# A fused attention and mixture-of-experts block: the order of every engine's attention steps, and of the window loop's loads, rewritten

### What is the reference?

```python
def reference(x, Wq, bq, Wk, bk, Wv, bv, Wo, bo, m, router_w, gate_up, down, sh_gate, sh_up, sh_down):
    # x is (4, 1024, 128) f32; 16 heads of 8
    h = layernorm(x)
    q, k, v = l2norm(proj(h, Wq, bq)), l2norm(proj(h, Wk, bk)), proj(h, Wv, bv)   # t / max(|t|, 1e-12)
    attn = einsum('bhid,bhjd->bhij', q, k) / 1024 ** sigmoid(m)                    # no softmax
    x = x + einsum('bhij,bhjd->bhid', attn, v).merge_heads() @ Wo + bo
    h = layernorm(x)
    logits = h @ router_w.T                       # 16 experts, the best one is taken
    s = sigmoid(max(logits))
    # each token goes to one expert e: rows scaled by s, F = 128
    gate, up = split((h * s) @ gate_up[e])
    routed = (up * silu(gate)) @ down[e]
    shared = silu(h @ sh_gate.T) * (h @ sh_up.T) @ sh_down.T     # width 512
    return x + shared + routed
```

### What does the change do?

The low parts of the turned rows (`hT[:, 1]`) are now made in place: the rows turned by TensorE are copied into the place of the low part as they are, and the subtraction writes over them once they have been used, for chunks 2 and 3 behind the scatters and for chunks 4 to 7 inside the expert loop. The casts of the weights stand first in ScalarE's step. Chunk s - 4 is ranked in step s instead of chunk s - 5, and its logits are taken ahead of its ranks in that step; the rows are turned a step sooner. The sums of squares get their lower bound on VectorE instead of an upper bound on their inverse on GpSimd. The two tables of windows (expert and row of each) are turned by TensorE into one row of one partition, and a group's four entries are read as one row. SyncE issues the loads of group q + 8 ahead of the store of group q, and ScalarE takes the scores of one group ahead instead of three.

```diff
+        with nc.sbuf_tensor("hT_whole", [P, 2, T], F32) as hT_whole:
+            pass
         hT = sb("hT", [P, 2, T], F32R)
...
+        def hT_raw(c):
+            return hT_whole[:, 1, Q * P * c:Q * P * c + Q * P]
...
         def of_windows(q, cells, engine, most):
-            return [table(cells[n:n + 1, 0:1], engine, most)[0] for n in windows(q)]
+            return table(cells[0:1, Q * q:Q * q + Q], engine, most)
...
# SyncE
             for q in range(NG):
+                if q + NQ < NG:
+                    sp.wait_ge(gT_mm, q + 1)
+                    load_windows(q + NQ)
                 sp.wait_ge(yg_rdy, q + 1)
                 n = windows(q)
                 sp.dma_start(y_tiles[:, n[0]:n[-1] + 1, :], yg[:, q % YRING, 0:len(n), :]).then_inc(y_st[q % YRING], 16)
-                if q + NQ < NG:
-                    sp.wait_ge(gT_mm, q + 1)
-                    load_windows(q + NQ)
...
# GpSimd
-                if kind == 1:
-                    g.tensor_scalar(rn[:, c % 2], rn[:, c % 2], 1e12, None, ALU.min).then_inc(rn_cap, 1)
-                pool.wait_ge(rn_cap, c + 1)
                 g.tensor_tensor(v, v, r, ALU.mult).then_inc(done, 1)
...
             def hT_lo(c):
                 pool.wait_ge(hT_hi_rdy, c + 1)
-                g.tensor_tensor(hT[:, 1, 512 * c:512 * c + 512], hT_raw[:, c % 2],
+                pool.wait_ge(log_mm, c + 1)
+                g.tensor_tensor(hT[:, 1, 512 * c:512 * c + 512], hT_raw(c),
                                 hT[:, 0, 512 * c:512 * c + 512].bitcast(F32), ALU.subtract).then_inc(hT_rdy, 1)
...
                     scale_heads(s - 1, 0, 0, q_rdy)
-                if live(s - 6):
-                    scatter(s - 6, 0)
-                if live(s - 4):
-                    hT_lo(s - 4)
-                if live(s - 6):
-                    scatter(s - 6, 1)
+                if live(s - 5):
+                    scatter(s - 5, 1)
                 if 1 <= s < 4:
                     weights_lo(s - 1)
                 if s in SPLIT_STEPS:
                     split_lo(SPLIT_STEPS.index(s))
-            scatter(3, 0)
-            hT_lo(5)
-            scatter(3, 1)
-            for c in range(4, NQ):
+                if s in (5, 6):
+                    hT_lo(s - 5)
+                if live(s - 4):
+                    scatter(s - 4, 0)
+            scatter(4, 1)
+            for c in range(5, NQ):
                 scatter(c, 0)
                 scatter(c, 1)
-            hT_lo(6)
-            hT_lo(7)
+            hT_lo(2)
+            hT_lo(3)
             for q in range(NG):
                 scale_rows(q)
+                if 5 <= q < 9:
+                    hT_lo(q - 1)
...
# ScalarE
             for s in range(NQ):
+                if 1 <= s < 4:
+                    weights_hi(s - 1)
+                if s in SPLIT_STEPS:
+                    split_hi(SPLIT_STEPS.index(s))
                 if live(s - 3):
                     take_x1(s - 3)
-                if live(s - 4):
-                    take_hT(s - 4)
                 square(s)
+                if live(s - 3):
+                    std(rs2, mv2, var2, std2, s - 3)
                 if live(s - 1):
                     qT_copy(s - 1)
                 if live(s - 4):
                     hT_hi(s - 4)
                 if live(s - 3):
-                    std(rs2, mv2, var2, std2, s - 3)
+                    norm_h(s - 3)
                 head_norms(s)
-                if live(s - 3):
-                    norm_h(s - 3)
+                if live(s - 1) and (s - 1) % 2:
+                    wb_copy((s - 1) // 2)
                 if live(s + 2):
                     std(rs1, mv1, var1, std1, s + 2)
-                if live(s - 1) and (s - 1) % 2:
-                    wb_copy((s - 1) // 2)
-                if 1 <= s < 4:
-                    weights_hi(s - 1)
-                if s in SPLIT_STEPS:
-                    split_hi(SPLIT_STEPS.index(s))
+                if live(s - 3):
+                    take_hT(s - 3)
...
             def x_hi_and_tanh(q):
                 if q == 0:
                     tanh_rows(0)
-                    tanh_rows(1)
-                    tanh_rows(2)
                 x_hi(q)
-                if q + 3 < NG:
-                    tanh_rows(q + 3)
+                if q + 1 < NG:
+                    tanh_rows(q + 1)
+                if 3 <= q < 7:
+                    hT_hi(q + 1)
...
# VectorE
+                dve.wait_ge(ss_done, c + 1)
+                v.tensor_scalar(ss[:, c % 2], ss[:, c % 2], 1e-24, None, ALU.max).then_inc(ssum, 1)
...
-                if live(s - 5):
-                    choose(s - 5)
+                if live(s - 3):
+                    x1_stats(s - 3)
+                if live(s - 4):
+                    choose(s - 4)
+                if live(s - 3):
+                    h_scales(s - 3)
+                head_sums(s)
                 if live(s - 1) and (s - 1) % 2:
                     mask_vk((s - 1) // 2)
-                if live(s - 3):
-                    x1_stats(s - 3)
-                head_sums(s)
-                if live(s - 5):
-                    place(s - 5)
-                if live(s - 3):
-                    h_scales(s - 3)
                 if live(s + 1):
                     x_scales(s + 1)
+                if live(s - 4):
+                    place(s - 4)
                 if live(s + 2):
                     x_stats(s + 2)
                 inv_norms(s)
...
             lo_shared(0, 0)
+            dve.wait_ge(win_mm, 1)
+            v.tensor_copy(win_row[:], ps_log[0:1, P:P + NG * Q])
+            v.tensor_copy(win_e[:], ps_log[0:1, 0:NG * Q]).then_inc(win_rdy, 1)
             act_shared(0, 2)
...
# TensorE
                 if live(s - 4):
-                    turn_h(s - 4)
+                    route(s - 4)
                 if live(s - 1):
                     v_by_k(s - 1)
                     turn_q(s - 1)
-                if live(s - 5):
-                    rank_tokens(s - 5)
-                if live(s - 1) and (s - 1) % 2:
-                    fold_wo((s - 1) // 2)
                 if live(s + 1):
                     project(s + 1)
                 if live(s - 4):
-                    route(s - 4)
+                    rank_tokens(s - 4)
+                if live(s - 1) and (s - 1) % 2:
+                    fold_wo((s - 1) // 2)
+                if live(s - 3):
+                    turn_h(s - 3)
...
-            gate_up_shared(0, 0)
-            gate_up_shared(0, 1)
             attend(5)
-            turn_h(4)
+            route(4)
             v_by_k(7)
             turn_q(7)
-            rank_tokens(3)
             fold_wo(3)
-            route(4)
+            rank_tokens(4)
             attend(6)
             turn_h(5)
-            rank_tokens(4)
             attend(7)
             route(5)
+            gate_up_shared(0, 0)
+            rank_tokens(5)
             turn_h(6)
             route(6)
-            rank_tokens(5)
+            gate_up_shared(0, 1)
             turn_h(7)
             rank_tokens(6)
             route(7)
...
             down_shared(0, 0)
+            pe.wait_ge(win_set, 1)
+            pe.wait_ge(rank_read, NQ + 1)
+            for n in range(2):
+                last = te.transpose(ps_log[0:1, P * n:P * n + P], win[:, n:n + 1], ident[:])
+            last.then_inc(win_mm, 1)
             gate_up_shared(0, 3)
```

More of the change, by code:

```diff
@@ L107, in build_block @@
         past_jump = sb("past_jump", [P, 1])
-        win_e = sb("win_e", [P, 1], I32)
-        win_row = sb("win_row", [P, 1], I32)
+        win = sb("win", [P, 2])
+        win_e = sb("win_e", [1, NG * Q], I32)
+        win_row = sb("win_row", [1, NG * Q], I32)
         gpos = sb("gpos", [P, NT], I32)
@@ L119, in build_block @@
             sq = sb_a("sq", [P, 2, Q, D])
-            hT_raw = sb_a("hT_raw", [P, 2, Q * P])
             qT = sb_a("qT", [P, RING, Q * P])
@@ L176, in build_block @@
         qkv_mm, qkv_sb, sq_done, ss_done = sem("qkv_mm"), sem("qkv_sb"), sem("sq_done"), sem("ss_done")
-        nrm, rn_rdy, rn_cap = sem("nrm"), sem("rn_rdy"), sem("rn_cap")
+        ssum, nrm, rn_rdy = sem("ssum"), sem("nrm"), sem("rn_rdy")
         v_rdy, q_rdy = sem("v_rdy"), sem("q_rdy")
@@ L186, in build_block @@
         scat = [sem("scat0"), sem("scat1")]
-        pad_rdy, pad_st, win_rdy, gpos_rdy = sem("pad_rdy"), sem("pad_st"), sem("win_rdy"), sem("gpos_rdy")
+        pad_rdy, pad_st, gpos_rdy = sem("pad_rdy"), sem("pad_st"), sem("gpos_rdy")
+        win_set, win_mm, win_rdy = sem("win_set"), sem("win_mm"), sem("win_rdy")
         s_gu_mm, s_silu, s_act_rdy, s_hi, s_spl_rdy, s_dn_mm = (
@@ L289, in load_windows @@
                     sp.dma_start(h_rows[:, n % NT, :], x_slots[bass.ds(rows[j], P), :]).then_inc(xg_ld[q % NQ], 16)
-            sp.wait_ge(win_rdy, 2)
+            sp.wait_ge(win_rdy, 1)
             sp.wait_ge(zero_st, 16)
@@ L467, in take_hT @@
                 act.wait_ge(hT_mm, c + 1)
[L468 to L471, removed]
```

(59 more changed lines are left out.)

### Where does the old version spend its time?

One profiled execution on the slowest core, in us unless ns is written; L12 is line 12 of the kernel. 1 busy time (PEld: TensorE's weight loads), 2 busy tenths in 40 slices (PEclk: granted clock), 3 DMA queues, 4 the chain that ended last, 5 costly groups with the idle time before them and its releaser, 6 DMA issues.

```text
span 279.3 us, 3768 instructions
## 1 busy us (share of the span) xinstructions
PE 213.1 (76%) x1051; PEld 168.2 (60%) x1051; DVE 157.9 (57%) x422; ACT 116.4 (42%) x235; POOL 125.2 (45%) x151
## 2 busy tenths in 40 slices
PE   0766396497988997959852787776999999999970
PEld 0335264375767775947631776666888677778740
DVE  2568376379998466464731252222646567767654
ACT  2423245554565266723511232212534555455640
POOL 4003844827586857666614331111100366765620
PEclk9997889869997799577965599776899999999997
DMA  4995206700010001115233333222222213222315
GB/s 123 310 336 161 76 0 184 187 3 0 1 37 24 19 28 42 48 59 151 66 77 77 83 75 79 76 78 67 75 77 95 67 39 85 63 60 76 86 28 150
DMA packets 33639, 23.54 MB, mean 84 GB/s; under 512 B 3154, under 2 KB 30804, under 8 KB 33620
## 3 DMA queue, kind: packets, MB, share of 16 engines
q1 hardware_dynamic: 30992, 18.85, 24.1%
q0 software_dynamic: 2048, 4.26, 5.3%
q10 hardware_dynamic: 580, 0.20, 0.3%
HBM read 13.87 MB, written 9.44 MB: 83 GB/s over the span
## 4 chain that ended last, share of the span: by engine, by line
PE 43%; SPq 11%; DMA 10%; ACT 9%; DVE 8%; issue 8%; POOL 8%; ACTq 1%; DVEq 0%; POOLq 0%
SPq L289 6%; PE quad_banks L1030 6%; PE quad_banks L1031 5%; PE quad_banks L1032 5%; DMA x_slots<-h_rows,pos 5%; SPq L225 5%; PE quad_banks L980 4%; POOL w_gu L370 3%; DMA h_rows<-x_slots 3%; PE bank L991 3%; ACT h_rows L458 3%; PE bank L1081 3%; PE bank L1083 2%; PE bank L1082 2%; DMA w_qkv<-L_attn_Wv 2%
## 5 line engine op out<-in xcount | busy, mean ns | idle before, releaser
L429 POOL DMA_INDIRECT h_rows<-y_slots,gpos x32 | 31.8, 993 | 40.0 <-DMA y_slots<-yg 23.3
L385 POOL DMA_INDIRECT x_slots<-h_rows,pos x32 | 31.3, 977 | 13.8 <-DMA x_slots<-h_rows,pos 8.2
L512 ACT ACTIVATE sg_act<-quad_banks 128x512 f32<-128x512 f32 x32 | 19.1, 597 | 38.4 <-PE quad_banks L1032 38.4
L780 DVE TENSOR_TENSOR s_act<-quad_banks,sg_act 128x512 f32<-128x512 f32 x32 | 22.1, 690 | 22.7 <-ACT sg_act L512 22.1
L980 PE MATMUL quad_banks<-w_c,xT 128*128 128x384 f32 x64 | 26.3, 565 | 0.6 <-issue 0.6
L914 DVE TENSOR_TENSOR e_act<-quad_banks,eg_act 128x512 f32<-128x512 f32 (+1 forms) x12 | 8.2, 680 | 32.8 <-ACT eg_act L624 32.8
L991 PE MATMUL bank<-qkv 128*128 128x128 f32 x64 | 12.0, 348 | 17.5 <-POOL qkv L360 17.5
L785 DVE TENSOR_TENSOR s_spl<-s_act,s_spl 128x512 fp32r<-128x512 f32 x32 | 24.0, 750 | 0.2
L991 PEld LDWEIGHTS bank<-qkv 128*128 128x128 f32 x64 | 10.7, 253 | 20.0 <-POOL qkv L360 14.0
L393 POOL TENSOR_SCALAR score<-squash 128x4 f32<-128x4 f32 x12 | 2.3, 193 | 41.7 <-ACT squash L610 41.7
L1081 PE MATMUL bank<-s_spl,sdT 128*128 128x512 f32 x32 | 15.0, 470 | 7.5 <-DVE s_spl L785 7.5
(11 more groups left out here) (149 smaller groups left out, 561.2 us busy)
## 6 DMA issues: line engine op xcount, KB each, us to landing
h_rows<-x_slots SPq DMA_DIRECT2D x47, 66.0 KB, 1.8
y_slots<-yg SPq DMA_DIRECT2D x11, 256.0 KB, 2.3
xT<-L_attn_x_turned SPq DMA_DIRECT2D x8, 256.0 KB, 6.5
xres<-L_attn_x SPq DMA_DIRECT2D x8, 256.0 KB, 6.4
w_raw<-L_ffn_gate_up_proj SPq DMA_DIRECT2D x4, 512.0 KB, 5.1
out<-xres SPq DMA_DIRECT2D x8, 256.0 KB, 2.3
x_slots<-zero_rows SPq DMA_DIRECT2D x16, 66.0 KB, 1.9
x_slots<-zero_rows SPq DMA_DIRECT2D x1, 990.0 KB, 13.0
```

The lines of the kernel that those rows point to most:

```text
L385: g.indirect_dma_start(out=x_slots, out_offset=bass.IndirectOffsetOnAxis(ap=pos[:, t:t + 1], axis=0), in_=h_rows[:, t, :], in_offset=None) ...
L429: g.indirect_dma_start(out=h_rows[:, t, 0:D], out_offset=None, in_=y_slots, in_offset=bass.IndirectOffsetOnAxis(ap=gpos[:, t:t + 1], axis= ...
L512: a.activation(sg_act[:, k % 2], pair[:, 2 * (k % 2)], ACT.Silu).then_inc(s_silu, 1)
L780: v.tensor_tensor(s_act[:, k % 2], pair[:, 2 * (k % 2) + 1], sg_act[:, k % 2], ALU.mult).then_inc(s_act_rdy, 1)
```

### How fast was the old version?

| | |
|---|---|
| time, median of 3 runs (range) | 282.04 us (281.54 to 282.19) |
| time of the profiled execution, its span | 281.08 us, 279.3 us |
| TensorE busy, mean granted clock | 213.1 us (76%), 0.877 |
| VectorE busy | 157.9 us (57%) |
| ScalarE busy | 116.4 us (42%) |
| GpSimd busy | 125.2 us (45%) |
| attention and routing | about 0 to 123 us |
| loads of windows and expert loop | about 139.6 to 216 us |
| shared expert's last six chunks | from about 216 us |

### What was predicted before the run?

The prediction took the kernel to be bound by order, with work waiting behind other work in three places, not by one engine. 282 - 10 - 4 - 12 - 2 = 254, plus 2 us for stalls: 256 us, range 247 to 267.

### Did it help?

The edit saved 8.3% of the run time.

The changed kernel takes 258.03 us (median of 4 runs, 256.41 to 258.5), and the kernel before, in all its runs beside it, 281.79 us. The ratio is 0.9171, 95% interval 0.9089 to 0.9252. The time lies inside the forecast range of 247 to 267 us, 2 us above the forecast of 256.

What follows compares the result with a forecast made beforehand.

Steps and rivals of the forecast that it cites:

- Attention, forecast 10 us: Attention steps: weight casts first and the norm cap off GpSimd save 2 to 3 us in each of four steps.
- 4 us for earlier scatters: Behind attention: low parts leaving GpSimd's queue and ranking a step sooner start scatters earlier, 4 us more.
- The pads and shared products as a floor: Before the expert loop: 16 pads, 10.92 us from the last counts, and shared expert's work keep most of their distance.
- The circle of 7.0 us: Expert loop: ScalarE's wait for loads behind stores needing its copy; breaking it saves 14 us less 2 over four groups.
- The start of the loop: First expert product no longer waits for three groups' scores ahead of the first cast: 2 us.
- the 2 us allowed for stalls: Whole kernel: 2 us added to the summed 254 us for new stalls.
- The feared side: Expert loop: load, score and scaling exposed, about 3 us for each of twelve groups; attention gains nothing; about 290 us; slower 0.05.

### Why was the prediction right in its total and wrong in its parts?

**The main cause.** The expert loop, not attention, made the gain: from the first expert product to the first gather of results (the loop stretch) it shrank from 63.56 to 44.41 us, 19.2 of the 22.5 us by which the span fell. Two mechanisms share it. First, a circle is broken. ScalarE took the scores of a group three ahead, waiting for that group's load; SyncE issued that load behind a store; the store waited for a copy that stood on ScalarE behind the wait. Each late group took 7.0 us. With the scores taken one group ahead and nothing else the kernel took 267.08 us; with the loads issued ahead of the store and nothing else, 266.34; with both, 262.02 and 263.42 (before: 279.81 on that chip). The traces of all three have a loop stretch of 51.9 to 52.1 us (the one with both is of an execution of 266.86 us), so either edit alone breaks the circle; why both together took 3 to 5 us less in all is open. Second, four table lookups of a group became one: with the window tables in one row added, the stretch is 44.50 us and the kernel took 256.35 and 257.48 us, with every attention step left as it was. The whole change took 258.03.

**Attention, forecast 10 us plus 4 us for earlier scatters: wrong.** The step that failed was to read a shorter early step as a shorter stage. The first part of it came true: steps 1 to 3 took 7.9, 8.1 and 9.3 us in place of 10.0, 11.2 and 10.7, and GpSimd scaled the heads of chunk 4 at 58.81 us against 66.50 (63.9 to 67.5 in the five traces with the old attention order). Then it was given back. From those heads to the heads of chunk 7, the last, the changed order takes 32.5 us (32.1 and 30.9 with two small reorderings, told below); the old order takes 26.4 to 27.9 us in all five of its traces. From there until VectorE knows the places of the pads, the changed order takes 32.3 us (32.7 and 30.7 with them), the old order 27.4 to 29.2. That is over 4 us and nearly 4 us, the whole lead. The places of the pads were known at 123.57 us against 123.01. The scatters themselves came true: the last one started at 128.14 us in place of 135.88, 7.7 us sooner. But the window loads wait for scatters and pads, and now the 16 pad stores, issued from 124.44 to 134.07 us, ended last, so the loads began only 1.7 us sooner. Since the old order alone spreads from 117.66 to 123.94 us at the pads, even 1.7 us can't be told from its spread.

What ate the lead is open. Two shared products stood in the routing tail; with them moved back ahead of attention chunk 5 the kernel took 256.31 us and its tail was 1.6 us shorter, within the spread of 1.8 us that tails of the old order show. With GpSimd's waits for slots cut from 27.2 to 10.7 us (slots written behind the norms of the step) the kernel took 259.09 us and the pads came no sooner, so these waits are not the cause. For the rest the trace suggests the rows that are now turned in the same step in which they are normalised: TensorE waits 7.8 us in all for ScalarE's normalisation ahead of these turns (1.7 us in the kernel before, which waited 8.5 us for GpSimd's heads instead), with the next attention products behind them, and VectorE waits 7.4 us for that attention's copy (4.1 us before). That reading was argued, not run.

**The pads and shared products as a floor: right.** The forecast said that pads and shared work keep most of their distance from the last counts. From pads known to first expert product it is 33.3 us before and 29.4 us after. In the changed kernel the chain that ended last runs through the shared products up to the first scores at 143.43 us, no longer through the window loads. With the two shared products early, the window loads began 5.4 us sooner than in the changed kernel, yet the first expert product only 2.2 us sooner.

**The circle of 7.0 us: right, in mechanism and about in size.** The forecast took 12 us from the late groups; breaking it gave 11.6 us (63.56 to 51.93). It named both orders as the cause, and didn't see that either edit alone suffices. Its 12 us over four groups mean 4.0 us a group; they came 4.1 to 4.3 us apart as long as each entry had its own lookup.

**The start of the loop, forecast 2 us: right.** From the first window load to the first product it was 16.7 us; with the scores one ahead alone 13.9 us, with the loads ahead of the store alone 17.0 us, so the scores made it. The whole change has 15.1 us, because shared products are last there.

**The tables in one row: missing from the sum.** The forecast priced them at nothing. They are worth 7.5 us in the loop (52.0 to 44.5 us): 47 lookups became 12 on SyncE and on TensorE, 0.30 us for four entries against 0.28 for one on SyncE. A group takes 3.19 us where it took 4.1. Attention fell about 12 us short of its 14; this unpriced term and the 2 us allowed for stalls cover most of that. That the total came out within 2 us is luck.

**The feared side, scores one ahead exposing 3 us in each group: only at the start.** The first turned groups come 3.3 us apart, behind cast, score and scaling in turn; from the fourth on TensorE covers them.

### What carries over to other kernels?

Follow a late transfer round the engines: if it is issued behind a store, and the store's data comes from the engine that waits for the transfer, the two in-order queues form a circle, and moving either wait breaks it. Count register lookups per iteration as work of the queue that makes them, and lay a table so that one lookup reads all entries of an iteration. When several things must land before a stage starts (here scatters and pads), gaining on one of them is worth only the way to the next. An engine's longest wait, and a lead in the first steps of a pipeline, are worth nothing until a later mark (here: pads known, first product) has moved.

### What did the runs show of the hardware?

A VectorE instruction of a few elements can last as long as a GpSimd one. These are the timelines of the changed kernel, GpSimd and VectorE, at two places.

```profile
41.20 2.35 POOL L376 TENSOR_TENSOR w_gu<-w_raw,w_gu 128x1024 fp32r<-128x1024 f32 x1
...
63.37 1.28 POOL L370 TENSOR_TENSOR hT<-hT_whole,hT 128x512 fp32r<-128x512 f32 x1
```

```profile
41.66 1.92 DVE L688 SCALAR_TENSOR_TENSOR nm<-mv,rs 128x4 f32<-128x4 f32 x1
...
62.76 1.93 DVE L762 CAST hot<-tally 128x16 fp32r<-128x16 f32 x1
```

The first ends at 43.58 us, GpSimd's at 43.55; the second at 64.69, GpSimd's at 64.65. Elsewhere the same instructions take 0.16 and 0.17 us. A shared expert's subtraction of 0.68 us took 2.67 us beside the two low parts that now follow the scatters. The Trainium skill ("SBUF — State Buffer", section "SBUF: two separate sides") says that GpSimd and VectorE have one pair of ports in common, held by one of them for a whole instruction while the other stands still; VectorE needs it in a 2-port mode or with two inputs from SBUF. The first row agrees: it has two such inputs and ends 0.03 us behind GpSimd's instruction. The second began at 62.76 us, during GpSimd's scatter (62.39 to 63.35 us), and stood through the subtraction behind it as well, longer than one instruction of GpSimd.

TensorE's clock fell in the changed kernel's step 6. Windows of 5 us from 60 us on (us, busy (x), granted clock, DMA share, GB/s):

```profile
60.00:65.00 5.00, 4.74 (x26) 1.00 0.08 27
65.00:70.00 5.00, 3.30 (x12) 0.69 0.09 28
70.00:75.00 5.00, 5.00 (x20) 0.50 0.10 31
75.00:80.00 5.00, 5.00 (x22) 0.79 0.00 2
```

It fell to 0.50, the lower of its two levels (1.2 GHz), after a wait of 1.93 us at 64.8 us, and eight attention products took 2.08 us in place of 1.16. The same window of the kernel before:

```profile
65.00:70.00 5.00, 2.98 (x24) 1.00 0.00 0
```

It was busy for less than here, and kept 1.00 up to 80 us (it stood at 0.50 from 55 to 60 us and at 0.66 from 90 to 95). What makes the difference is open. The slower step may have given back some of the lead, but not most: with VectorE's slots put behind the norms of the step (the kernel of 259.09 us), TensorE had 0.97 and 0.69 in the windows from 65 and 70 us in place of 0.69 and 0.50, and the way from the heads of chunk 4 to those of chunk 7 was 32.1 us in place of 32.5.
